# Zero-filling two scratch buffers in slices inside the causal attention, with key and query loads two groups later

## The chip, the cores and the metric

The kernel runs on one core of a Trainium2 chip. TensorE (PE), VectorE (DVE), ScalarE (ACT), GpSimd (POOL) and SyncE (SP) each run their own instruction stream and meet at semaphores. A transfer is issued from one engine's queue, here mostly SP's (q1) and ACT's (q10), and is carried out by the core's 16 DMA engines. The metric is device time in microseconds of one execution, the median of the runs.

## The reference

Four layers of cross-attention and feed-forward work on x of shape (4, 512, 512). The change touches the second attention, which is causal, has 16 heads of 32 and ends in an output projection:

```python
    def _L1_xattn_ref(q, latent_kv, Wq, Wkv_expand, Wout):
        ...
        scores = jnp.einsum('bhqd,bhkd->bhqk', qh, kh) * inv_sqrt_d
        causal = jnp.tril(jnp.ones((sq, sk), dtype=bool))
        scores = jnp.where(causal, scores, jnp.finfo(scores.dtype).min)
        attn = jax.nn.softmax(scores, axis=-1)
        out = jnp.einsum('bhqk,bhkd->bhqd', attn, vh)
        out = out.transpose(0, 2, 1, 3).reshape(b, sq, H)
        return out @ Wout.T
```

Two later mixtures of experts (in the second and the third layer) scatter token rows into DRAM scratch tensors, `gathered1` (2048 rows of 512 floats, 4 MB) and `gathered2` (6144 rows, 12 MB). Slots to which no token goes must read as zero, so both are filled with zeros once, and so is one row of `answers1`. Only that fill, and the loads of the causal attention, are affected by the change.

## The kernel before

`build_program` runs one stage after another; each stage is a block in which every engine has its own program, and a block ends for all engines together. The causal attention is `stage_attend_causal`, and the projection behind it is `stage_project`.

The attention works on 32 groups (`GROUPS`), each one batch and two heads. A group needs a query tile `qT` and a key tile `kT`. SP loads them with six DMAs (`load`, L1237), each of 2 x 32 rows of 2 KB, that is 128 KB: high and low parts, for products in split precision. The value tile comes over ACT's queue with two DMAs of 64 KB in pieces of 128 bytes (`load_values`, L1351). There are 8 buffers of each (`SLOTS`).

The softmax needs the maximum of each row before the exponentials, so PE computes the scores twice:

1. `scores` (L1280, with the mask at L1281) of group s + 3 (`LEAD` = 3), which DVE reduces to maxima (L1397). DVE splits and transposes them (`split_maxima`, L1410).
2. SP writes the transposed maxima to DRAM (`send_max`, L1242, `tops<-at_across`), waits until they have landed, and reads them back into two extra rows of `qT` (`put_max`, L1251, `at_qT<-tops`, two DMAs).
3. `scores_T` (L1293) of group s uses those rows, so that the maximum is already subtracted; ACT takes the exponential (L1367), POOL masks the diagonal, PE multiplies by the values (L1306), ACT moves the result (L1360), PE turns it (L1311) and DVE divides (L1415, L1418).

One turn of this is a "slot" s. In slot s PE does `scores_T` of group s and `scores` of group s + 3, interleaved. SP does, in this order, `send_max` and `put_max` of group s + 2 and then `load` of group s + 6 (`AHEAD` = 6). ACT ends its slot with the value load of group s + 6. Before slot 0, SP loads six groups and then sends and puts the maxima of groups 0 and 1; PE does the scores of groups 0 to 2. The order of each engine's program is fixed by the code; only semaphores tie the engines together. SP's program has no second thread: whatever it waits for holds up everything behind it.

`stage_project` turns the attention's result and multiplies it by the output weights, 16 row tiles in a row (PE L1826, L1836; DVE L1879, L1873; ACT L1862; POOL L1815). Its SP program loads the weights (L1794), waits for them, and then calls `clear_slots`, which issues three DMAs (L2639, L2640) and waits until all have landed.

Of the kernel before, what the change touches and what calls it, by code (L numbers as in the profile page):

```python
# [6 lines left out]
ALU = mybir.AluOpType  # L7
# [7 lines left out]
P = 128  # L15
B, S, D = 4, 512, 512
DC = D // P
TB = S // P
NT = B * TB
N = B * S  # L20
DMA = 16
EXPERTS1, CAP1 = 4, N // 4
EXPERTS2, TOP2 = 8, 2
BLOCK2 = 256
# [4 lines left out]
def row(t, i):  # L29

    return t[:, bass.ds(i, 1), :].rearrange("p o f -> p (o f)")
# [1102 lines left out]
        stage_norm(k, nm, xT=xT, joined=room, woven=Woven)  # L1134


def stage_attend_causal(k, nm, q_parts, k_parts, values, tops, y_g, factor):


    HD, H, PARTS = HEAD1, 2, 3  # L1140
    USED = PARTS * HD
    PAIRS = H * TB
    RING, SLOTS, LEAD, AHEAD = PAIRS, 8, 3, 6
    OW = P // H
    ROUND = GROUPS // B
    ROUNDS = (GROUPS - 1 - AHEAD) // ROUND
    LOADS, PUTS = 2 * PARTS, H
    FIRST, LAST, MOVE, RES = (5, 7), (0, 2), 2, 5
    MASKED = -1e30
# [2 lines left out]
    with stage_room(k) as room:  # L1152
# [22 lines left out]

        def all_slots(engine, slot):

            slot(0, 0, 0, AHEAD)
            with engine.Fori(0, ROUNDS) as j:
                for r in range(ROUND):  # L1180
                    slot(ROUND * j + r + 1, r + 1, j, AHEAD)
            for s in range(ROUND * ROUNDS + 1, GROUPS):
                slot(s, s - ROUND * ROUNDS, ROUNDS, GROUPS - 1 - s)

# [42 lines left out]
        @block.sync  # L1227
        def _(sp):

            def load(place, j):  # L1230

                b, n = batch_piece(place, j)
                r, tokens = place % SLOTS, bass.ds(b * S, S)
                for tile, (hi, lo), order in ((qT[r], q_parts, (0, 1, 0)), (kT[r], k_parts, (0, 0, 1))):
                    for i, src in enumerate((hi, lo)[o] for o in order):
                        rows = src[n * H * HD:(n + 1) * H * HD, tokens].rearrange("(h d) t -> d h t", h=H)
                        sp.dma_start(tile[i * HD:(i + 1) * HD, :, :].bitcast(F32), rows).then_inc(landed[r], DMA)  # L1237

            def send_max(place, g):

                sp.wait_ge(max_turned, g + 1)
                sp.dma_start(tops[place % 4, :, :], across[place % 2][:, :]).then_inc(max_out, DMA)  # L1242

            def put_max(place, g):

                r = place % SLOTS
                sp.wait_ge(max_out, DMA * (g + 1))
                rows = tops[place % 4, :, :].rearrange("(b h o t) i -> h o t b i", b=TB, h=2 * H, o=2)
                for h in range(H):
                    dst = qT[r][USED:USED + 2, h, :].bitcast(F32).rearrange("o (t b i) -> o t b i", t=TB, b=TB)  # L1250
                    sp.dma_start(dst, rows[h]).then_inc(put[r], DMA)  # L1251

            sp.wait_ge(keys_cleared, SLOTS)
            for g in range(AHEAD):
                load(g, 0)
            for g in range(2):
                send_max(g, g)
                put_max(g, g)

            def slot(s, place, j, ahead):  # L1260
                if ahead >= 2:
                    send_max(place + 2, s + 2)
                    put_max(place + 2, s + 2)
                if ahead >= AHEAD:
                    load(place + AHEAD, j)

            all_slots(sp, slot)

        @block.tensor
        def _(pe):  # L1270
# [70 lines left out]
        @block.scalar  # L1341
        def _(act):
            act.sem_inc(exped, 2)
            act.wait_ge(consts, CONSTS)

            def load_values(place, j):

                b, n = batch_piece(place, j)
                for h in range(H):
                    rows = values[bass.ds(b * S, S), (n * H + h) * HD:(n * H + h + 1) * HD].rearrange("(t p) d -> p t d", p=P)  # L1350
                    act.dma_start(vals[place % SLOTS][:, :, h, 0:HD], rows).then_inc(v_landed[place % SLOTS], DMA)  # L1351

            for g in range(AHEAD):
                load_values(g, 0)

            def move_res(g):
                act.wait_ge(valued, RING + PAIRS * (g + 1))
                if not is_first(g):
                    act.wait_ge(turned_res, g)
                act.activation(resT[:, :], res[:, :], ACT.Copy).then_inc(res_moved, 1)  # L1360

            def slot(s, place, j, ahead):
                for n in range(PAIRS):
                    width = S - n // H * P
                    act.wait_ge(scoredT, PAIRS * s + n + 1)
                    act.wait_ge(valued, PAIRS * s + n + 1)
                    act.activation(probs[n][:, 0:width], scoreT[turn_of(n)][:, 0:width], ACT.Exp, scale=factor).then_inc(exped, 1)  # L1367
                    if n == MOVE and not is_first(s):
                        move_res(s - 1)
                if ahead >= AHEAD:  # L1370
                    load_values(place + AHEAD, j)

            all_slots(act, slot)
            move_res(GROUPS - 1)

# [393 lines left out]
            add(GROUPS - 1, GROUPS - 1 - ROUND * ROUNDS, ROUNDS)  # L1769


def stage_project(k, nm, q_g, weights, beside):

    PIECES = q_g.shape[1] // B
    with stage_room(k) as room:
        ctx, block = room.memory, room.block
        raw, w_hi, w_lo = k.sb(ctx, f"{nm}_raw", [P, DC, D]), k.sb(ctx, f"{nm}_w_hi", [P, DC, D], F32R), k.sb(ctx, f"{nm}_w_lo", [P, DC, D], F32R)
        fed = [k.sb(ctx, f"{nm}_fed{s}", [P, D]) for s in range(2)]  # L1780
# [11 lines left out]
        @block.sync  # L1792
        def _(sp):
            sp.dma_start(raw[:, :, :], weights).then_inc(landed, DMA)  # L1794
            sp.wait_ge(landed, DMA)
            beside(sp)

        @block.scalar
        def _(act):
# [4 lines left out]
        def _(dve):  # L1804
            dve.wait_ge(w_hi_made, 1)
            dve.tensor_tensor(w_lo[:, :, :], raw[:, :, :], w_hi[:, :, :].bitcast(F32), ALU.subtract).then_inc(w_lo_made, 1)

        @block.gpsimd
        def _(pool):
            one = k.ones[:, 0:D // PIECES].rearrange("p (o f) -> p o f", o=1).to_broadcast([P, PIECES, D // PIECES])  # L1810
            with pool.Fori(0, B) as b:
                for t in range(TB):
                    pool.wait_ge(turned, TB * b + t + 1)
                    pool.tensor_tensor(gap[:, t:t + 1], k.ones[:, 0:1], k.ones[:, 0:1], ALU.mult)
                    pool.tensor_tensor(fed[t % 2][:, :].rearrange("p (n f) -> p n f", n=PIECES), place(b, t), one, ALU.mult).then_inc(fed_made, 1)  # L1815

# [47 lines left out]
        @block.vector  # L1864
        def _(dve):
            dve.sem_inc(lo_made, 2)
            dve.sem_inc(taken, 2)

            def take(b, t):
                dve.wait_ge(product, 2 + TB * b + t + 1)  # L1870
                o = out[t % 2][:, :]
                xt = row(k.x, b * TB + t)
                dve.tensor_tensor(xt, xt, o, ALU.add).then_inc(taken, 1)  # L1873

            def body(b, first):
                for t in range(TB):
                    dve.wait_ge(hi_made, TB * b + t + 1)
                    dve.wait_ge(product, TB * b + t + 1)
                    dve.tensor_tensor(lo[t % 2][:, :, :], turned_ps[t % 2][:, :, :], hi[t % 2][:, :, :].bitcast(F32), ALU.subtract)\  # L1879
                       .then_inc(lo_made, 1)  # L1880
                    if t > 0:
                        take(b, t - 1)
                    elif not first:
                        take(b - 1, TB - 1)

            body(0, True)
            with dve.Fori(1, B) as b:
                body(b, False)
            take(B - 1, TB - 1)
# [719 lines left out]
GROUPS = B * 8  # L2609
# [10 lines left out]
def build_program(nc, dram, out):  # L2620
# [4 lines left out]
    with ExitStack() as program:  # L2625
# [6 lines left out]
        zeros = k.sb(early, "zeros", [P, D])  # L2632
        slots_cleared = program.enter_context(nc.semaphore("slots_cleared"))

        def clear_slots(sp):

            for name in ("gathered1", "gathered2"):
                rows = scratch[name].rearrange("(t p) d -> p t d", p=P)
                sp.dma_start(rows, zeros[:, :].rearrange("p (o d) -> p o d", o=1).to_broadcast([P, rows.shape[1], D])).then_inc(slots_cleared, DMA)  # L2639
            sp.dma_start(scratch["answers1"][N:N + 1, :], zeros[0:1, :]).then_inc(slots_cleared, DMA)  # L2640
            sp.wait_ge(slots_cleared, 3 * DMA)

        stage_load(k, zeros)

# [15 lines left out]
        with ExitStack() as ctx:  # L2660
            stage_causal_inputs(k, "n2", dram["wq1"], dram["wkv1"], dram["ctxT"], (scratch["q_hi"], scratch["q_lo"]),
                                (scratch["k1_hi"], scratch["k1_lo"]), (scratch["k_hi"], scratch["k_lo"]), scratch["values1"])
            y_g = k.sb(ctx, "a1_y", [P, GROUPS, TB, 2 * HEAD1])
            stage_attend_causal(k, "at1", (scratch["q_hi"], scratch["q_lo"]), (scratch["k1_hi"], scratch["k1_lo"]), scratch["values1"],
                                scratch["tops"], y_g, 1.0 / np.sqrt(HEAD1))
            stage_project(k, "o1", y_g, dram["wout1"], clear_slots)
        early.close()
        stage_clear(k)
        ctx_g = k.sb(program, "ctx_g", [P, GROUPS, TB, HEAD2])
# [180 lines left out]
```

## Time and profile before

| | |
|---|---|
| median of 3 runs | 3797.1 us (3796.04 to 3799.12) |
| the profiled execution | 3797.1 us, span 3795.3 us |
| busy in the span | PE 3136.6 us (83%), DVE 2296.1, ACT 1812.3, POOL 533.2 |
| mean granted TensorE clock | 0.905 of full speed |
| q1 (SP) | 334.20 MB, 28.7% of 16 engines' span |
| q10 (ACT) | 24.65 MB, 2.2% |
| the causal attention | some 745 to 1040 us of the span |
| the projection | some 1040 to 1104 us |

The span runs from the first to the last instruction; the execution's own time is 1.8 us longer. Since a block ends for all its engines together, a stage costs what its last engine takes. So a change is read in its own stages: who waits there, for whom, and what ends last. The profile's list of the chain that ended last covers only the last part of the span, behind these stages, and says nothing of them.

### The profile page before, as it was taken

The page shows a single profiled execution, that of the slowest core. Times are in us where ns is not written, and L with a number is a line of the kernel's source. Part 1 is how long each engine was busy: PE and PEld are TensorE (multiplying, and loading weights), DVE is VectorE, ACT ScalarE, POOL GpSimd, SP SyncE. Part 2 cuts the span into 40 slices and gives each one's busy share as a digit, 9 for nine tenths or more (in the row PEclk, how much of TensorE's full clock was granted, in tenths as well). Part 3 has the DMA queues.
Part 4 walks back from the last instruction along what each step waited for, and adds up shares of the span by engine and source line. Part 5 has one row for each costly group of instructions (what it writes and reads, how often), then busy time and mean ns, then how long its engine had stood idle before and what let it go on. Part 6 is the DMA issues. An engine that isn't in the chain of part 4 may idle for free. (4 is left out here: it accounts for less than half of the span.)

```text
span 3795.3 us, 60298 instructions
## 1 busy us (share of the span) xinstructions
PE 3136.6 (83%) x15890; PEld 2164.5 (57%) x15894; DVE 2296.1 (60%) x3970; ACT 1812.3 (48%) x3138; POOL 533.2 (14%) x1034
## 2 busy tenths in 40 slices
PE   4339998789872799928889699899898789979998
PEld 2127776645451688823333377888776333337886
DVE  6964445455443333369889454566466789956555
ACT  5553333434430455526677433566433577763343
POOL 2420000034422000040000130122111000010000
PEclk7659998879985899968999899999999799989999
DMA  4324444655361333352121262666543422202233
GB/s 143 137 101 137 138 135 147 244 126 113 80 233 42 122 110 105 105 168 86 48 53 47 76 213 83 208 241 235 182 144 99 132 52 53 55 29 83 94 96 114
DMA packets 259120, 456.43 MB, mean 120 GB/s; under 512 B 90852, under 2 KB 90980, under 8 KB 258450
## 3 DMA queue, kind: packets, MB, share of 16 engines
q1 hardware_dynamic: 191858, 334.20, 28.7%
q0 software_dynamic: 22480, 96.23, 7.4%
q10 hardware_dynamic: 44656, 24.65, 2.2%
q8 instruction: 39, 0.64, 0.1%
q14 instruction: 87, 0.71, 0.1%
HBM read 342.73 MB, written 109.58 MB: 119 GB/s over the span
## 5 line engine op out<-in xcount | busy, mean ns | idle before, releaser
L1701 DVE TENSOR_REDUCE at_maxima<-psum 128x1 f32<-128x512 f32 (+1 forms) x768 | 613.5, 860 | 55.3 <-PE psum L1602 53.7
L1680 ACT ACTIVATE at_probs<-psum 128x512 f32<-128x512 f32 x1024 | 528.7, 604 | 235.5 <-PE psum L1618 227.2
L1618 PE MATMUL psum<-at_qT,at_kT 50*128 50x512 f32 x1024 | 384.7, 456 | 94.3 <-ACT at_probs L1680 53.5
L585 PE MATMUL psum<-f_xT_hi,ffn_w_hi 128*128 x1024 | 406.8, 397 | 9.9 <-DVE ffn_w_lo L498 2.2
L585 PE MATMUL psum<-f_xT_lo,ffn_w_hi 128*128 x1024 | 405.8, 396 | 0.0
L1602 PE MATMUL psum<-at_kT,at_qT 48*128 48x512 f32 x1024 | 388.1, 481 | 10.0 <-DVE at_maxima L1701 7.7
L1618 PEld LDWEIGHTS psum<-at_qT,at_kT 50*128 50x128 f32 x1024 | 173.8, 190 | 386.4 <-ACT at_probs L1680 286.7
L1631 PE MATMUL psum<-at_probs,at_vals 128*32 128x512 f32 x2048 | 280.8, 621 | 0.0
L602 PE MATMUL psum<-ffn_w_hi,ffn_hid_hi 128*128 128x512 f32 x768 | 269.2, 391 | 1.3 <-ACT ffn_hid_hi L648 1.3
L393 PE MATMUL psum<-ident,n_normed 128*128 128x128 f32 x512 | 103.0, 372 | 199.4 <-ACT n_normed L356 158.8
L490 ACT ACTIVATE ffn_w_hi<-ffn_w_raw 128x512 fp32r<-128x512 f32 x262 | 161.4, 633 | 155.9 <-PE psum L607 99.7
L585 PEld LDWEIGHTS psum<-f_xT_hi,ffn_w_hi 128*128 128x128 f32 x1024 | 193.9, 189 | 56.7 <-issue 12.2
L498 DVE TENSOR_TENSOR ffn_w_lo<-ffn_w_raw,ffn_w_hi 128x512 fp32r<-128x512 f32 x262 | 176.5, 686 | 76.5 <-ACT ffn_w_hi L490 76.4
L585 PEld LDWEIGHTS psum<-f_xT_lo,ffn_w_hi 128*128 128x128 f32 x1024 | 193.9, 189 | 44.4
L393 PEld LDWEIGHTS psum<-ident,n_normed 128*128 128x128 f32 x512 | 85.7, 194 | 217.1 <-issue 147.6
L607 PE MATMUL psum<-ffn_w_hi,ffn_hid_lo 128*128 128x512 f32 x768 | 205.4, 389 | 0.7 <-DVE ffn_hid_lo L692 0.7
L585 PE MATMUL psum<-f_xT_hi,ffn_w_lo 128*128 x512 | 202.0, 394 | 0.0
L604 PE MATMUL psum<-ffn_w_lo,ffn_hid_hi 128*128 128x512 f32 x512 | 199.5, 390 | 0.0
L1602 PEld LDWEIGHTS psum<-at_kT,at_qT 48*128 48x128 f32 x1024 | 176.1, 195 | 28.5 <-DVE at_maxima L1701 22.5
L688 DVE TENSOR_TENSOR n_normed<-n_normed,psum 128x512 f32<-128x512 f32 (+1 forms) x88 | 60.4, 687 | 204.6 <-ACT n_normed L645 204.2
L1367 ACT ACTIVATE at_probs<-psum 128x512 f32<-128x512 f32 (+3 forms) x256 | 103.8, 440 | 153.9 <-PE psum L1293 153.2
L692 DVE TENSOR_TENSOR ffn_hid_lo<-n_normed,ffn_hid_hi 128x512 fp32r<-128x512 f32 x128 | 88.6, 692 | 139.9 <-ACT n_normed L653 91.6
(381 smaller groups left out, 6806.3 us busy)
## 6 DMA issues: line engine op xcount, KB each, us to landing
ffn_w_raw<-in_stream SPq DMA_DIRECT2D x262, 256.0 KB, 2.8
ffn_w_hi<-quantized SPq DMA_DIRECT2D x66, 512.0 KB, 3.5
ffn_w_hi<-quantized SPq DMA_DIRECT2D x65, 256.0 KB, 3.1
at_qT<-q_hi SPq DMA_DIRECT2D x256, 64.0 KB, 2.2
ffn2a_w_raw<-in_shared2a SPq DMA_DIRECT2D x26, 512.0 KB, 3.6
ffn2b_w_raw<-in_shared2b SPq DMA_DIRECT2D x26, 512.0 KB, 3.6
qz_raw<-in_stream SPq DMA_DIRECT2D x17, 768.0 KB, 4.3
quantized<-qz_quant POOLq DMA_DIRECT2D x16, 768.0 KB, 3.5
```

What stands on the lines that cost most here:

```text
L393: mm = pe.transpose(turned_ps[u][:, c, :], normed[u][:, c * P:(c + 1) * P], k.ident[:, :])
L490: act.activation(hi[slot][:, :], raw[slot][:, :], ACT.Copy).then_inc(made, 1)
L498: dve.tensor_tensor(lo[slot][:, :], raw[slot][:, :], hi[slot][:, :].bitcast(F32), ALU.subtract).then_inc(made, 1)
L585: mm = pe.matmul(hid_ps[h][s][0:n, :], wt[s][:, w], xt[:, c, bass.ds(b * S, S)], start=(c == 0 and i == 0), stop=(c == DC - 1 and i == len ...
L602: pe.matmul(out[t][:, :], hid_hi[s][0:n, tok], w2_hi[s][0:n, :], start=first, stop=False)
L604: pe.matmul(out[t][:, :], hid_hi[s][0:n, tok], w2_lo[s][0:n, :], start=False, stop=False)
L607: mm = pe.matmul(out[t][:, :], hid_lo[s][0:n, t * P:(t + 1) * P], w2_hi[s][0:n, :], start=False, stop=last)
L1602: mm = pe.matmul(score[n % 4][:, :], qT[r][half(par, USED), jj, t * P:(t + 1) * P], kT[r][half(par, USED), :], start=True, stop=True)
L1618: pe.matmul(scoreT[turn_of(n)][:, :], kT[r][half(h % 2, USED + 2), t * P:(t + 1) * P], qT[r][half(h % 2, USED + 2), h // 2, :], start=True ...
L1631: pe.matmul(res[h * OW:(h + 1) * OW, :], vals[place % 2][:, t, :], probs[n % RING][:, :], start=(t == 0), stop=(t == TB - 1), tile_positio ...
L1680: act.activation(probs[n % RING][:, :], scoreT[turn_of(n)][:, :], ACT.Exp, scale=factor).then_inc(exped, 1)
L1701: dve.tensor_reduce(maxima[:, h:h + banks, t], scores, AX.X, ALU.max).then_inc(maxed, 1)
```

## The change

Two things are changed.

First, `AHEAD` = 6 becomes `LEAD + 1` = 4. Four groups, not six, are loaded before the first slot, and slot s loads group s + 4, for the keys and queries on SP and for the values on ACT. The number of buffers stays at 8.

Second, the zero fill leaves `stage_project` and its SP queue, and goes into `stage_attend_causal` on ACT's queue, in 32 slices. At the end of each slot ACT issues a slice of `gathered1` (128 pieces of 1 KB) and one of `gathered2` (384 pieces of 1 KB), together 0.5 MB; the single row of `answers1` goes out in slot 0. SP waits for all of them at the end of the attention stage. The projection's SP program is then only the load of its weights.

`stage_project` also gains parameters that are not used here (`joined`, `rows_made`, `between`, `onto_x=True`), which leave its instructions as they were.

```diff
-def stage_attend_causal(k, nm, q_parts, k_parts, values, tops, y_g, factor):
+def stage_attend_causal(k, nm, q_parts, k_parts, values, tops, y_g, factor, clear_slots, slots_cleared):
...
-    RING, SLOTS, LEAD, AHEAD = PAIRS, 8, 3, 6
+    RING, SLOTS, LEAD = PAIRS, 8, 3
...
-            for g in range(AHEAD):
+            for g in range(LEAD + 1):
                 load(g, 0)
...
-                if ahead >= AHEAD:
-                    load(place + AHEAD, j)
+                if ahead > LEAD:
+                    load(place + LEAD + 1, j)
 
             all_slots(sp, slot)
+            sp.wait_ge(slots_cleared, (2 * GROUPS + 1) * DMA)
...
-                if ahead >= AHEAD:
-                    load_values(place + AHEAD, j)
+                if ahead > LEAD:
+                    load_values(place + LEAD + 1, j)
+                clear_slots(act, s)
...
             sp.dma_start(raw[:, :, :], weights).then_inc(landed, DMA)
-            sp.wait_ge(landed, DMA)
-            beside(sp)
...
-        def clear_slots(sp):
+        def clear_slots(act, s):
 
-            for name in ("gathered1", "gathered2"):
-                rows = scratch[name].rearrange("(t p) d -> p t d", p=P)
-                sp.dma_start(rows, zeros[:, :].rearrange("p (o d) -> p o d", o=1).to_broadcast([P, rows.shape[1], D])).then_inc(slots_cleared, DMA)
-            sp.dma_start(scratch["answers1"][N:N + 1, :], zeros[0:1, :]).then_inc(slots_cleared, DMA)
-            sp.wait_ge(slots_cleared, 3 * DMA)
+            for name, count in (("gathered1", N // GROUPS), ("gathered2", (BLOCKS2 + 1) * BLOCK2 // GROUPS)):
+                part = count * D // P
+                src = zeros[:, 0:D // 2].rearrange("p (o d) -> p o d", o=1).to_broadcast([P, 2 * part // D, D // 2])
+                dst = scratch[name][bass.ds(s * count, count), :].rearrange("r d -> (r d)").rearrange("(p c d) -> p c d", p=P, d=D // 2)
+                act.dma_start(dst, src).then_inc(slots_cleared, DMA)
+            if isinstance(s, int) and s == 0:
+                act.dma_start(scratch["answers1"][N:N + 1, :], zeros[0:1, :]).then_inc(slots_cleared, DMA)
```

In SP's order, this is the piece of the difference just ahead of the first maxima of the attention stage. `at_qT`, `at_kT` are the tiles, `q_hi` and so on their DRAM sources, `tops` the maxima in DRAM, `at_across` the transposed maxima.

```order
-L1237 DMA at_qT<-q_hi 32x2x512
-L1237 DMA at_qT<-q_lo 32x2x512
-L1237 DMA at_qT<-q_hi 32x2x512
-L1237 DMA at_kT<-k_hi 32x2x512 x2
-L1237 DMA at_kT<-k_lo 32x2x512
 L1242 DMA tops<-at_across 128x32
 L1251 DMA at_qT<-tops 2x16x32 x2
```

The loads of one group (six DMAs) are taken out here, and those of a second one just above, so that the first maxima stand behind 24 loads and no longer behind 36.

In ACT's order, this is the end of a slot in the loop of the attention stage, before the change: the last exponentials (L1367), the two value loads (L1351), and the first exponential of the next slot.

```order
L1367 ACTIVATE at_probs<-psum 128x128 x2
L1351 ISA
L1351 DMA at_vals<-values 128x4x32
L1351 ISA
L1351 DMA at_vals<-values 128x4x32
L1365 ISA
L1367 ACTIVATE at_probs<-psum 128x512
```

And the same place with the change, where the lines are one further down and L2649 is the fill:

```order
L1368 ACTIVATE at_probs<-psum 128x128 x2
L1352 ISA
L1352 DMA at_vals<-values 128x4x32
L1352 ISA
L1352 DMA at_vals<-values 128x4x32
L2649 ISA
L2649 DMA gathered<-zeros 128x256
L2649 ISA
L2649 DMA gathered<-zeros 384x1x256
L1366 ISA
L1368 ACTIVATE at_probs<-psum 128x512
```

Two DMAs now stand between the value loads and the first exponential of the next slot. In the loop SP's own order reads the same before and after; only which group its loads fetch is another.

## Rows read from the trace of the kernel before

**Rows 1.** Waits, 740 to 1040 us: us in total, times, longest.
```profile
PE psum L1293 <- DMA at_qT<-tops: 19.6, 9, 7.5
```

**Rows 2.** Timeline, transposes of the maxima (L1410): start, duration, what.
```profile
792.71 0.21 DVE L1410 STREAM_TRANSPOSE at_across<-at_split 128x32 f32<-128x32 f32 x1
805.24 0.21 DVE L1410 STREAM_TRANSPOSE at_across<-at_split 128x32 f32<-128x32 f32 x1
...
898.84 0.21 DVE L1410 STREAM_TRANSPOSE at_across<-at_split 128x32 f32<-128x32 f32 x1
907.55 0.21 DVE L1410 STREAM_TRANSPOSE at_across<-at_split 128x32 f32<-128x32 f32 x1
...
1019.90 0.21 DVE L1410 STREAM_TRANSPOSE at_across<-at_split 128x32 f32<-128x32 f32 x1
```

**Rows 3.** Timeline, SP's queue, 896 to 914 us, one slot.
```profile
905.28 1.26 SPq L1251 DMA_DIRECT2D at_qT<-tops  x2
906.75 0.32 SPq L1237 DMA_DIRECT2D at_qT<-q_hi  x1
...
909.55 0.35 SPq L1242 DMA_DIRECT2D tops<-at_across  x1
913.89 1.26 SPq L1251 DMA_DIRECT2D at_qT<-tops  x2
```

**Rows 4.** Timeline, PE and ACT around the same slot.
```profile
899.88 0.50 PE L1293 MATMUL psum<-at_qT,at_kT 98*128 98x512 f32 x1 [1.44 <-DMA at_qT<-tops]
...
906.34 1.12 ACTq L1351 DMA_DIRECT2D at_vals<-values  x2
```

**Rows 5.** Timeline, another slot, 839 to 849 us.
```profile
840.03 0.94 ACTq L1351 DMA_DIRECT2D at_vals<-values  x2
...
841.30 0.60 ACT L1367 ACTIVATE at_probs<-psum 128x512 f32<-128x512 f32 x1 [1.13 <-PE psum L1293]
...
842.82 0.32 SPq L1237 DMA_DIRECT2D at_qT<-q_hi  x1
...
848.59 1.26 SPq L1251 DMA_DIRECT2D at_qT<-tops  x2
```

**Rows 6.** Landing times of the key and query loads (L1237).
```profile
DMA to landing us min/median/max: 2.4/3.5/8.4
```

**Rows 7.** Timeline, start of the attention stage.
```profile
768.15 0.21 DVE L1410 STREAM_TRANSPOSE at_across<-at_split 128x32 f32<-128x32 f32 x1
...
773.20 0.42 SPq L1242 DMA_DIRECT2D tops<-at_across  x1
...
775.16 0.33 PE L1281 MATMUL psum<-at_mask,at_ident 128*128 128x128 bf16 x1
...
780.25 1.44 SPq L1251 DMA_DIRECT2D at_qT<-tops  x2
782.99 0.79 PE L1293 MATMUL psum<-at_qT,at_kT 98*128 98x512 f32 x1 [7.50 <-DMA at_qT<-tops]
```

**Rows 8.** Timeline, tail of the attention stage.
```profile
1020.14 0.32 SPq L1242 DMA_DIRECT2D tops<-at_across  x1
1021.55 1.25 SPq L1251 DMA_DIRECT2D at_qT<-tops  x2
...
1035.86 0.45 ACT L1367 ACTIVATE at_probs<-psum 128x128 f32<-128x128 f32 x2 [0.93 <-PE psum L1293]
```

**Rows 9.** Windows: stretch, length, busy PE, PEld, DVE, ACT, POOL, PEclk, DMA share, GB/s.
```profile
799.00:802.00 3.00, 3.00 (x12) 1.59 (x11) 1.41 (x3) 1.27 (x4) 1.30 (x6) 0.50 0.60 160
...
958.00:960.00 2.00, 2.00 (x9) 0.95 (x6) 0.00 (x0) 0.00 (x0) 0.00 (x0) 0.50 0.50 120
```

**Rows 10.** Windows of the projection stage, and the fill's first issue.
```profile
1060.00:1070.00 10.00, 10.00 (x52) 8.27 (x51) 4.42 (x7) 1.97 (x4) 4.47 (x7) 1.00 1.03 387
...
1090.00:1100.00 10.00, 10.00 (x51) 8.27 (x50) 4.55 (x7) 1.80 (x3) 1.94 (x3) 1.00 0.00 1
```

**Rows 11.** Timeline, SP's queue in the projection stage.
```profile
1044.70 4.78 SPq L2639 DMA_DIRECT2D gathered<-zeros  x2
```

More of the change, by code:

```diff
@@ L1142, in stage_attend_causal @@
     PAIRS = H * TB
-    RING, SLOTS, LEAD, AHEAD = PAIRS, 8, 3, 6
+    RING, SLOTS, LEAD = PAIRS, 8, 3
     OW = P // H
     ROUND = GROUPS // B
-    ROUNDS = (GROUPS - 1 - AHEAD) // ROUND
+    ROUNDS = (GROUPS - 1 - LEAD - 1) // ROUND
     LOADS, PUTS = 2 * PARTS, H
@@ L1176, in all_slots @@
         def all_slots(engine, slot):
-            slot(0, 0, 0, AHEAD)
+            slot(0, 0, 0, LEAD + 1)
             with engine.Fori(0, ROUNDS) as j:
                 for r in range(ROUND):
-                    slot(ROUND * j + r + 1, r + 1, j, AHEAD)
+                    slot(ROUND * j + r + 1, r + 1, j, LEAD + 1)
             for s in range(ROUND * ROUNDS + 1, GROUPS):
@@ L1351, in load_values @@
                     act.dma_start(vals[place % SLOTS][:, :, h, 0:HD], rows).then_inc(v_landed[place % SLOTS], DMA)
-            for g in range(AHEAD):
+            for g in range(LEAD + 1):
                 load_values(g, 0)
@@ L1769, in _, with stage_project @@
             add(GROUPS - 1, GROUPS - 1 - ROUND * ROUNDS, ROUNDS)
-def stage_project(k, nm, q_g, weights, beside):
+def stage_project(k, nm, q_g, weights, onto_x, joined=None, rows_made=None, between=None):
     PIECES = q_g.shape[1] // B
-    with stage_room(k) as room:
+    with stage_room(k, joined) as room:
         ctx, block = room.memory, room.block
@@ L1806, in _ @@
             dve.tensor_tensor(w_lo[:, :, :], raw[:, :, :], w_hi[:, :, :].bitcast(F32), ALU.subtract).then_inc(w_lo_made, 1)
+        if between is not None:
+            between()
         @block.gpsimd
@@ L1813, in _ @@
                     pool.wait_ge(turned, TB * b + t + 1)
+                    if rows_made is not None:
+                        pool.wait_ge(rows_made[0], TB * b + t + 1 + rows_made[1])
                     pool.tensor_tensor(gap[:, t:t + 1], k.ones[:, 0:1], k.ones[:, 0:1], ALU.mult)
@@ L1871, in take @@
                 o = out[t % 2][:, :]
-                xt = row(k.x, b * TB + t)
-                dve.tensor_tensor(xt, xt, o, ALU.add).then_inc(taken, 1)
+                if onto_x:
+                    xt = row(k.x, b * TB + t)
+                    dve.tensor_tensor(xt, xt, o, ALU.add).then_inc(taken, 1)
+                else:
+                    dve.tensor_copy(place(b, t), o.rearrange("p (n f) -> p n f", n=PIECES)).then_inc(taken, 1)
             def body(b, first):
@@ L2664, in build_program @@
             stage_attend_causal(k, "at1", (scratch["q_hi"], scratch["q_lo"]), (scratch["k1_hi"], scratch["k1_lo"]), scratch["values1"],
-                                scratch["tops"], y_g, 1.0 / np.sqrt(HEAD1))
-            stage_project(k, "o1", y_g, dram["wout1"], clear_slots)
+                                scratch["tops"], y_g, 1.0 / np.sqrt(HEAD1), clear_slots, slots_cleared)
+            stage_project(k, "o1", y_g, dram["wout1"], onto_x=True)
         early.close()
```

## The prediction

> **What bounds the kernel now.** I read the page's busy shares, then windows over the two stages that the change touches, then the waits of the attention stage, and last the timelines of SP's queue and of DVE's transposes, since SP's program is what the diff rearranges.
>
> In the projection stage the zero fill costs nothing. It is issued at 1044.70 [rows 11] and keeps the DMA engines full (share 1.03, 387 GB/s) while PE is busy 10.00 of 10 us; in 1090 to 1100 the DMA engines are idle (0.00) and PE is still busy 10.00 of 10, with the same number of matmuls, 52 and 51 [rows 10]. So PE ends the stage well after the fill has landed, and the fill doesn't slow it.
>
> The attention stage has two regimes. From the transpose at 805.24 to the one at 898.84 there are 13 slots, at 93.6 / 13 = 7.20 us each [rows 2]: that is PE's own pace. After that PE waits for the maxima that SP reads back, 19.6 us in 9 waits [rows 1], and a slot is longer (907.55 - 898.84 = 8.71 us [rows 2]). The reason is SP's own loop: reading back starts at 905.28 and again at 913.89, 8.61 us later [rows 3]. Its parts are 1.47 us for the two read-backs, 2.80 us for six loads, and 4.34 us from the issue of the next maxima (909.55) to their landing (913.89). On an empty queue that landing takes 1021.55 - 1020.14 = 1.41 us [rows 8]; here the maxima stand behind 768 KB of loads in the same queue. SP lags by more than a slot: the maxima transposed at 898.84 are only sent at 909.55 [rows 2, 3]. PE can bear that lag because two groups of loads more lie ahead, and because maxima are wanted two slots after they are made.
>
> **The change part by part.**
>
> *Fill out of the projection:* 0 us, hidden behind PE as above. Bounds -1 to +1.
>
> *Start of the stage:* SP issues 36 loads before the first maxima. These are ready at 768.15 + 0.21, are sent at 773.20, land at 780.25, and PE starts slot 0 at 782.99, after 7.50 us idle [rows 7]. With 24 loads, 12 fewer at 2.80 / 6 = 0.47 us [rows 3], SP is free at 773.20 - 5.6 = 767.6, and the sending comes at 768.4, right when the maxima are ready. They still have loads ahead of them, so I take the 4.34 us of rows 3 and not 1.41. Landing is then 772.8, read back by 775.5, and PE, which finishes its first scores at 775.16 + 0.33 [rows 7], starts slot 0 at about 776.3. Gain 6.7 us; bounds 4 and 7.5, which is the whole idle time.
>
> *Loads two groups later:* this makes a new ring. PE in slot p needs the loads of group p + 3. Before, SP issued them in its slot p - 3; now in its slot p - 1, behind the send and read-back of group p + 1. So: scores of group p + 3 -> transpose -> SP sends, waits, reads back -> loads of group p + 5 -> PE's scores in slot p + 2. Once round is two slots. The terms:
> - from PE's start to the transpose done, 907.55 + 0.21 - 899.88 = 7.9 us [rows 2, 4];
> - sending and landing, now on a drained queue, 1.41 [rows 8], and 0.1 for the semaphore;
> - read-back, 1.47 [rows 3];
> - from the first load's issue until the queue is drained, read off the maxima that stand right behind: 848.59 - 842.82 = 5.8 us when the value loads went before (840.03) [rows 5], 913.89 - 906.75 = 7.1 us when they run beside them [rows 3, 4].
>
> The sum is 7.9 + 1.5 + 1.5 + 5.8 to 7.1 = 16.7 to 18.0, or 8.35 to 9.0 us a slot. It replaces 7.95 us, the mean of 27 slots from 805.24 to 1019.90 [rows 2]. Before, SP's lag was paid from a stock of loaded groups over the first 13 slots; now there is no stock, and PE is on the ring from the start.
>
> A lower bound: a load lands in 2.4 to 3.5 us after its issue when little stands ahead [rows 6], and the last of six is issued some 2.3 us after the first. That gives 4.7 for the last term, 15.6 for the ring and 7.8 us a slot.
>
> For the same term the Trainium skill ("DMA: Bandwidth & Descriptors", Anatomy of one DMA) says that a DMA costs about 2 us fixed and then its bytes at 436 GB/s. For six loads issued over 2.8 us that would be an estimate of 4.9 us, and a slot near 7.9; rows 3 and 5 have 7.1 and 5.8, and I go by them.
>
> *The slices:* 16.8 million bytes at 387 GB/s [rows 10] are 43 us, which agrees with an issue at 1044.70 and idle engines from 1090 on [rows 10, 11]; a 32nd is 1.4 us of all 16 engines in each slot. The pieces are 1 KB and no longer 2 KB, which the trace does not show for zeros; if the number of pieces counts and not the bytes, it is 2.8. ACT issues them right after its value loads, some 1 us after 906.34 [rows 4], so they meet the maxima on their way or the loads behind them. The ring takes two slots and passes one to two slices. Fully hidden they add 0; one slice at 1.4 adds 0.7 to a slot; two at 1.4 add 1.4. I take one slice, 0.7. What the Trainium skill says in the same page (Issuing engines are not separate DMA queues) is that transfers from any engine run on the same 16 DMA engines and interleave. By it, ACT's queue is no way round.
>
> *ACT's issue time:* two more DMAs, 0.94 us by the value loads (840.03 to 840.97). The next exponential starts at 841.30 [rows 5], so 0.33 us are free and 0.6 a slot would show at PE's pace. On the ring every second slot waits over 1 us anyway, and I take 0; at worst 0.3 a slot, 8 us.
>
> *End of the stage:* the last slice is issued after 1035.86 + 0.45 [rows 8], and SP waits for it; a slice's issue and transfer, some 3 us, end about where the stage does, near 1040, so 0 to 1 us.
>
> Sum: a slot of 8.7 (the middle of the ring without slices) + 0.7, less 0.2 because slices leave the maxima's landing partly free, is 9.2. 27 x (9.2 - 7.95) = +33.8; start -6.7; end +1: +28 us. The profiled execution took 3797.1 us, which is the median too, so no correction: 3825 us.
>
> TensorE's clock is left at zero in this sum. It stood at 0.50 through the start, with slots of 805.24 - 792.71 = 12.53 us [rows 2, 9]. Without the idle 7.50 us it may rise earlier, worth up to 5 us; and with more waiting it may fall again, as at 958 [rows 9], each time some 5 us (one slot at 12.5 for one of 7.2).
>
> **The rivals.**
>
> 1. *Ring as forecast, slices hidden* between the loads, since the engines' share in the stage leaves room. 8.7 a slot: +20 - 6.7 = +13, 3811 us. For it: a ring with waits has drained moments. Against: ACT's slot ends just when SP sends.
> 2. *Slices in full, or the clock falls.* 9.8 to 10.3 a slot: +50 to +63, less 6.7, or the forecast with four to six falls of the clock: 3845 to 3860. For it: the clock fell in the waits of the second regime. Against: PE's own 7.2 us of work still fill over three quarters of a 9.2 us slot.
> 3. *Faster: the loads are in time.* If six loads land in 4.7 us, the ring gives 7.8 a slot, below the 7.95 of now; 27 x -0.15 = -4, start -6.7: 3786 us. It decides at a ring of 15.9 us, i.e. a load term under 5.0 us. Against: both slots read above have more, though there SP was issuing with no pause between.
> 4. *No change:* the start's gain and an earlier clock, 12 us, pay for a ring of 8.35 with hidden slices (+11): 3797 us.
>
> **How the numbers follow.** The forecast has a chance of 0.45 (3816 to 3838), rival 1 0.19, rival 2 0.20, rival 3 0.07, rival 4 0.09. What this kernel's measurement can tell from no change is 0.2%, 7.6 us. Rival 4 and a little of rivals 1 and 3 lie within it: 0.11; faster 0.06; slower 0.83. The range goes from 3800 to 3862: it leaves out rivals 3 and 4 and the far end of rival 2.
>
> **What would show it.** In the changed profile: the matmuls of the scores wait on DMAs of `at_kT` or `at_qT<-q`, over 20 us in all, in about every second slot, and the waits on `at_qT<-tops` shrink to some us. Transposes alternate between a short gap and one above 10 us, mean 9.2. Slot 0 starts near 776. The projection stage is as long as before, with idle DMA engines. I am wrong if the transposes keep 7.20 us through the middle of the stage, if the waits stay with `tops`, or if the projection gets shorter.

## The result, and the profile after

The changed kernel took 3851.16 us (median of 4, 3848.49 to 3873.94) against 3796.57 us for the kernel before (median of 4 runs of the same session), a ratio of 1.0156 with a 95% interval of 1.0117 to 1.0196. It is slower, by 55 us between the medians (the ratio alone gives 59), where 28 were forecast. The profiled execution took 3850.08 us with a span of 3848.2 us, 52.9 us more than before.

| from the profiles | before | after |
|---|---|---|
| span | 3795.3 us | 3848.2 us |
| mean granted TensorE clock | 0.905 | 0.898 |
| q1 (SP) | 334.20 MB | 317.42 MB |
| q10 (ACT) | 24.65 MB | 41.43 MB |
| slot 0 starts (first `scores_T`) | 782.99 | 774.87 |
| transpose of group 4 | 805.24 | 798.50 |
| transpose of group 31 | 1019.90 | 1080.23 |
| weights of the projection issued | 1039.88 | 1100.60 |
| router weights issued, right behind the projection | 1106.11 | 1167.17 |

The account of the 52.9 us: the first slots -6.7, the 27 slots between the transposes of groups 4 and 31 +67.1 (281.7 for 214.7 us), the tail of the stage +0.4, the projection +0.3, and -8.2 behind it. That last part lies in stages with the same instructions in both kernels: the first maxima of the next attention stage were sent 62.3 us later, and the last of the last attention stage 55.2 us later. No cause was sought for it; executions of the kernel before differ among themselves by more (3781.55 to 3812.11 us on one chip). So the loss is in the slots.

The waits of the attention stage in the changed profile (line waited for: us in total, times, longest):

```profile
PE psum L1281 <- DMA at_kT<-k_lo: 57.4, 15, 19.9
PE psum L1294 <- DMA at_qT<-tops: 1.3, 1, 1.3
```

Where 19.6 us in 9 waits stood on the maxima [rows 1], 1.3 us are left; instead PE waits for the loads 14 times besides the one at the start (19.9), 37.5 us in all, 13 of them 2.3 to 3.3 us long and one 0.9. That is the predicted exchange. But 37.5 us of new waits for 12.1 us of old ones (19.6 less the 7.5 at the start, which the slots do not hold) explain +25 us and not +67. The windows over the 27 slots, before and after, show where the rest is (stretch, length, busy PE, PEld, DVE, ACT, POOL, PEclk, DMA share, GB/s):

```profile
805.24:1019.90 214.66, 202.61 (x1189) 112.26 (x1187) 126.16 (x351) 101.09 (x243) 91.11 (x432) 0.96 0.49 107
798.50:1080.23 281.73, 245.12 (x1188) 131.78 (x1186) 129.57 (x351) 102.06 (x243) 91.16 (x432) 0.81 0.55 138
```

For the same matmuls (1189 and 1188) PE is busy for 245.1 us where it was busy for 202.6. Of the +67.1 us, 24.6 are idle time and 42.5 are longer matmuls, at a mean granted clock of 0.81 where it was 0.96.

The transposes of the maxima, one per slot (start, duration), answer to [rows 2]:

```profile
847.14 0.21 DVE L1412 STREAM_TRANSPOSE at_across<-at_split 128x32 f32<-128x32 f32 x1
860.54 0.21 DVE L1412 STREAM_TRANSPOSE at_across<-at_split 128x32 f32<-128x32 f32 x1
867.86 0.21 DVE L1412 STREAM_TRANSPOSE at_across<-at_split 128x32 f32<-128x32 f32 x1
880.71 0.21 DVE L1412 STREAM_TRANSPOSE at_across<-at_split 128x32 f32<-128x32 f32 x1
```

Gaps of 13.4, 7.3 and 12.9 us: two slots take 20.2 to 20.7 us here, and 20.9 in the mean of the 27. A slot in which PE waits 2.5 us is not 2.5 but some 6 us longer than 7.2. The timeline of SP's queue shows one turn of the ring:

```profile
860.78 0.35 SPq L1242 DMA_DIRECT2D tops<-at_across  x1
862.60 1.26 SPq L1251 DMA_DIRECT2D at_qT<-tops  x2
864.07 0.32 SPq L1237 DMA_DIRECT2D at_qT<-q_hi  x1
...
880.94 0.35 SPq L1242 DMA_DIRECT2D tops<-at_across  x1
```

and the timeline of PE the rest of it:

```profile
867.29 0.50 PE L1294 MATMUL psum<-at_qT,at_kT 98*128 98x512 f32 x1
870.25 0.50 PE L1281 MATMUL psum<-at_kT,at_qT 96*128 96x512 f32 x1 [2.46 <-DMA at_kT<-k_lo]
...
872.75 0.52 PE L1281 MATMUL psum<-at_kT,at_qT 96*128 96x384 f32 x1
...
882.43 0.34 PE L1281 MATMUL psum<-at_kT,at_qT 96*128 96x384 f32 x1
```

Sending to landing 862.60 - 860.78 = 1.8 us, read-back 1.5, first load issued to PE's start 870.25 - 864.07 = 6.2, PE's start to the end of the transpose 880.71 + 0.21 - 870.25 = 10.7. In the kernel before, the same stretch, from the first matmul of the scores, began here:

```profile
900.22 0.39 PE L1280 MATMUL psum<-at_kT,at_qT 96*128 96x512 f32 x1
```

It ended with the transpose at 907.55 + 0.21 [rows 2]: 7.5 us. The same matmul (128 x 384, L1281) takes 0.52 us behind the wait and 0.34 a slot later. The windows say why:

```profile
867.29:870.25 2.96, 0.50 (x4) 0.19 (x2) 0.55 (x3) 0.60 (x1) 0.23 (x3) 1.00 1.07 233
870.25:877.00 6.75, 6.75 (x27) 3.91 (x29) 3.35 (x6) 2.92 (x6) 2.35 (x11) 0.60 0.56 151
```

In the wait the granted clock is 1.00 (2.4 GHz); in the 6.75 us behind it the mean is 0.60, so for most of them it is 0.50 (1.2 GHz). Over all slots it is 0.81. PE waits, then works at half speed in the very stretch on which the ring stands, and so the ring is 3.1 us longer. Over the 6.75 us behind each of the 13 long waits the mean clock is 0.50 to 0.65. The Trainium skill ("TensorE: Matmul & The Clock Gate", HAM oscillation — how this bites in real kernels) says that a kernel whose rounds of matmuls are each followed by a wait for a DMA can lose the full clock anew in every round, so that each round starts at half rate. By that rule the trace agrees, with 0.81 over the slots and a fall in nearly every pair.

The trace of the kernel before already held this. Two of its waits on the maxima, with the windows behind them:

```profile
933.88 0.50 PE L1293 MATMUL psum<-at_qT,at_kT 98*128 98x512 f32 x1 [1.79 <-DMA at_qT<-tops]
951.22 0.50 PE L1293 MATMUL psum<-at_qT,at_kT 98*128 98x512 f32 x1 [2.39 <-DMA at_qT<-tops]
...
933.88:940.63 6.75, 6.75 (x42) 4.04 (x44) 3.72 (x9) 3.71 (x9) 2.89 (x14) 1.00 0.57 123
951.22:957.97 6.75, 6.75 (x28) 3.92 (x30) 3.35 (x6) 3.53 (x7) 2.61 (x12) 0.65 0.42 112
```

Its six waits of 0.4 to 1.8 us in the slots were each followed by 6.75 us at 1.00; the two longest, 2.39 and 2.98 us, by a mean of 0.65 and 0.56, in slots of 12.7 and 14.3 us. The prediction's pair of 2 x 9.2 = 18.4 us, for 14.4 us of PE's own work, implies waits of some 4 us, which are of the longer kind.

The projection, of which the prediction said that nothing would come back:

```profile
1150.00:1160.00 10.00, 10.00 (x52) 8.26 (x51) 4.56 (x7) 2.15 (x4) 2.88 (x4) 1.00 0.00 0
```

The DMA engines are idle now where they moved 387 GB/s [rows 10], and PE does the same 52 matmuls in 10 us.

### The profile page after: what moved, and what is told of

The parts are those of the page before. It is cut to its first block and busy times, and to the rows that moved or that the text cites. A ratio compares the mean times of both kernels' runs of the same rounds, so it can differ in the third digit from the quotient of the medians.

```text
span 3848.2 us, 60456 instructions
## 1 busy us (share of the span) xinstructions
PE 3172.0 (82%) x15890; PEld 2181.3 (57%) x15894; DVE 2300.5 (60%) x3970; ACT 1812.8 (47%) x3138; POOL 534.9 (14%) x1034
## 3 DMA queue, kind: packets, MB, share of 16 engines
q1 hardware_dynamic: 183632, 317.42, 26.5%
q10 hardware_dynamic: 62066, 41.43, 3.6%
## 5 line engine op out<-in xcount | busy, mean ns | idle before, releaser
L585 PEld LDWEIGHTS psum<-f_xT_hi,ffn_w_hi 128*128 128x128 f32 x1024 | 194.5, 190 | 58.0 <-issue 13.2
L1399 DVE TENSOR_REDUCE at_maxima<-psum 128x1 f32<-128x512 f32 (+3 forms) x256 | 117.9, 487 | 117.6 <-PE psum L1282 114.9
```

Of the source, the lines that this page charges most:

```text
L585: mm = pe.matmul(hid_ps[h][s][0:n, :], wt[s][:, w], xt[:, c, bass.ds(b * S, S)], start=(c == 0 and i == 0), stop=(c == DC - 1 and i == len ...
```

## The experiments

Two things were open: which of the two changes costs, and whether the lower clock is a cause of the long ring or goes along with it. Ratios are to the kernel before, run beside it on the same chip. A profile is of one execution; where mean slots are given, they are over the 27 slots as above (7.95 us before, 10.43 with the change).

**1. Later loads alone, slices alone.** The first is the kernel before with

```diff
-    RING, SLOTS, LEAD, AHEAD = PAIRS, 8, 3, 6
+    RING, SLOTS, LEAD, AHEAD = PAIRS, 8, 3, 4
```

> The kernel before with AHEAD = 4 alone; the zero fill stays in the projection. Ring theory with the clock (the loads of group s + 4 close a ring over two slots, every wait in it lets TensorE's clock fall for some 7 us, and that lengthens the ring): PE waits on at_kT in every second slot, pairs of slots near 19.6 us (the changed kernel's 20.4 less some 0.8 for the slices), in all 3836 to 3845 us. Ring without a lasting fall of the clock: pairs of 16.7 to 17.5, 3803 to 3815. Rival, the slices are the cost: within 4 us of the kernel before, 3793 to 3801.

Measured: 3853.69 us, ratio 1.016 (1.0119 to 1.0200), all of the change's loss, and above the 3836 to 3845 that I expected. The profiled execution was the fastest of the four (3832.88 us, mean slot 9.50), and it shows the ring at two paces. Its transposes early and late in the stage:

```profile
840.57 0.21 DVE L1410 STREAM_TRANSPOSE at_across<-at_split 128x32 f32<-128x32 f32 x1
847.77 0.21 DVE L1410 STREAM_TRANSPOSE at_across<-at_split 128x32 f32<-128x32 f32 x1
860.97 0.21 DVE L1410 STREAM_TRANSPOSE at_across<-at_split 128x32 f32<-128x32 f32 x1
...
1003.30 0.21 DVE L1410 STREAM_TRANSPOSE at_across<-at_split 128x32 f32<-128x32 f32 x1
1011.21 0.21 DVE L1410 STREAM_TRANSPOSE at_across<-at_split 128x32 f32<-128x32 f32 x1
1020.08 0.21 DVE L1410 STREAM_TRANSPOSE at_across<-at_split 128x32 f32<-128x32 f32 x1
```

and the windows of those two pairs:

```profile
838.00:858.00 20.00, 17.28 (x90) 9.54 (x88) 9.56 (x26) 7.79 (x18) 6.78 (x32) 0.84 0.39 96
1003.00:1020.00 17.00, 15.08 (x89) 8.18 (x89) 9.41 (x27) 7.43 (x18) 6.71 (x32) 1.00 0.48 111
```

Two slots take 20.4 us where the clock falls (0.84) and 16.8 us where it stays (1.00), in one execution of one kernel, for the same work (90 and 89 matmuls). 16.8 is the lower end of the ring as it was worked out, 16.7. Where the clock falls, the pair is 20.4 with no slice in it; the 19.6 that I expected was too low.

The second is the changed kernel with `AHEAD` put back to 6:

```diff
-            for g in range(LEAD + 1):
+            for g in range(AHEAD):
                 load(g, 0)
...
-                if ahead > LEAD:
-                    load(place + LEAD + 1, j)
+                if ahead >= AHEAD:
+                    load(place + AHEAD, j)
```

> The changed kernel with AHEAD = 6 again: only the slices of the fill on ACT's queue. Ring theory: no wait on at_kT; the slices stand between the maxima and lengthen SP's own loop from 8.6 us towards 9.5, so waits on at_qT<-tops grow and begin earlier: 3810 to 3825. Rival, the slices are the cost: near the changed kernel, 3840 to 3855. If slices are hidden in the gaps: 3795 to 3800.

Measured: 3797.43 us, ratio 1.0018 (0.9994 to 1.0042). No wait on `at_kT` after the first, as expected, but the 14 us or more that I expected from a longer loop of SP did not come; the time is that of slices hidden in the gaps:

```profile
PE psum L1281 <- DMA at_kT<-k_lo: 22.1, 1, 22.1
PE psum L1294 <- DMA at_qT<-tops: 16.8, 6, 7.5
...
DMA to landing us min/median/max: 1.5/3.7/8.1
```

The maxima land after 3.7 us in the median, as against 3.6 before, and PE waits for them no more than before. Its mean slot is 8.08 us. So the rival "the slices are the cost" falls, and so does my price of 0.7 us a slot. The loss comes with the later loads alone.

**2. The clock as a cause.** The changed kernel with matmuls of no use (identity times ones into a score bank that is overwritten right after) in front of PE's wait:

```diff
-            def scores(g, place, j, n):
+            def scores(g, place, j, n, filler=0):
...
                 if n == 0:
+                    if filler:
+                        pe.wait_ge(maxed, PAIRS * g + n + 1)
+                        for _ in range(filler):
+                            pe.matmul(score[0][:, 0:P], k.ident[:, :], k.ones[:, :], start=True, stop=True, skip_group_check=True)
                     pe.wait_ge(landed[r], LOADS * DMA * (use(place, j) + 1))
...
-                        scores(s + LEAD, place + LEAD, j, n)
+                        scores(s + LEAD, place + LEAD, j, n, filler=FILLER)
```

With 16 of them:

> The changed kernel with 16 extra matmuls of 128x128 (identity times ones, overwritten afterwards) on PE ahead of its wait for the loads in each slot that computes scores, some 2 us of work placed in the 2.5 us wait. The output is the same. Theory that the clock's fall after each wait carries most of the loss: the clock stays at 1.00, PE's part of the ring goes from 10.7 back to 7.9 us, pairs from 20.4 to about 17.7, and the time to 3812 to 3825. Rival, only the transfers set the ring: pairs stay at 20.4 or grow by up to 2, 3850 to 3880.

Measured: 3858.87 us, ratio 1.0183 (1.0139 to 1.0228). The time lies in the range of the rival, but this one told nothing on the question, because it was mis-sized. From 800 to 1030 us:

```profile
800.00:1030.00 230.00, 230.00 (x1622) 162.99 (x1620) 99.33 (x276) 79.66 (x193) 71.65 (x340) 1.00 0.51 136
```

PE is busy 230 of 230 us at a clock of 1.00, and every slot takes 10.78 us: 7.2 and 16 x 0.22 = 3.6. I had put in 2 us by my own estimate, and it was more than the wait to be filled. It did show that neither wait nor lower clock is left when PE has work. With 6 of them:

```diff
-    FIRST, LAST, MOVE, RES, FILLER = (5, 7), (0, 2), 2, 5, 16
+    FIRST, LAST, MOVE, RES, FILLER = (5, 7), (0, 2), 2, 5, 6
```

> The changed kernel with 6 in place of 16 extra matmuls (1.3 us, since each of the 16 took 0.22) ahead of PE's wait for the loads. The output is the same. PE's own pace is then 7.2 + 1.3 = 8.5 us a slot, a pair 17.1; the ring without a fall of the clock is 16.7 to 17.7. Theory that waits cost twice, once as waits and once as a lower clock after them: the clock stays at 1.00, slots of 8.5 to 8.9 us, 3800 to 3815. Rival, the transfers alone set the ring: pairs stay at 20.4, 3845 to 3860.

Together with it the changed kernel ran again on the same chip:

> The changed kernel itself, on the same chip as the three others, so that they can be set against it: 3845 to 3860, pairs of slots of 20.4 us with the clock at 0.50 for some 7 us in each, as in its first profile.

Measured: with 6 extra matmuls 3814.68 us, ratio 1.0084 (1.0056 to 1.0113); the changed kernel again 3867.09 us, 1.0189 (1.0162 to 1.0216), above the 3845 to 3860 that I expected. More work on PE makes the kernel 52 us faster by the medians, and 40 us by the ratios. The windows of the one with the extra work,

```profile
800.00:1030.00 230.00, 223.84 (x1442) 140.83 (x1440) 119.57 (x335) 95.03 (x230) 85.93 (x410) 1.00 0.63 165
```

and of the changed kernel's second profile:

```profile
800.00:1030.00 230.00, 197.06 (x930) 105.65 (x929) 101.18 (x274) 80.46 (x191) 71.48 (x338) 0.78 0.54 136
```

At 1.00 the mean slot is 9.04 us, a little above the 8.5 to 8.9 expected; at 0.78 it is 10.95. Both kernels issue the same transfers in the same order. The rival, that the transfers alone set a ring of 20.4 us, falls.

**3. The ring itself.** If the loads are late because they stand behind the landing and the read-back of the maxima, then moving them in front of these, or one slot earlier, must open the ring. First, one slot earlier: the kernel with the slices alone, and in it

```diff
-    RING, SLOTS, LEAD, AHEAD = PAIRS, 8, 3, 6
+    RING, SLOTS, LEAD, AHEAD = PAIRS, 8, 3, 5
```

> The changed kernel with AHEAD = 5, so that the loads for PE's slot p + 1 are issued in SP's slot p - 1 and one more slot of slack lies in the ring (three slots for 25 us). Ring theory: the ring asks 25 / 3 = 8.4 us at most, which is no more than SP's own loop, so at_kT waits all but vanish: 3792 to 3810. Rival, any shortening of the stock of loaded groups costs in proportion: half way, 3815 to 3830.

Measured: 3788.72 us, ratio 1.0005 (0.9987 to 1.0023).

```profile
PE psum L1281 <- DMA at_kT<-k_lo: 30.9, 12, 20.3
```

Apart from the first wait, 10.6 us in 11 are left of 37.5 us in 14. One more group in stock takes nearly all of the loss away, and not half of it. In its profile the mean slot is 8.22 us; the clock still fell in three of the 27 slots (14.0, 11.9 and 12.8 us). Second, the changed kernel with nothing but SP's order changed:

```diff
                 if ahead >= 2:
                     send_max(place + 2, s + 2)
-                    put_max(place + 2, s + 2)
                 if ahead > LEAD:
                     load(place + LEAD + 1, j)
+                if ahead >= 2:
+                    put_max(place + 2, s + 2)
```

> The changed kernel (AHEAD = 4, slices on ACT's queue) with SP issuing the loads of group s + 4 between the sending and the reading back of the maxima of group s + 2. That takes the landing (1.8 us) and the read-back (1.5 us) out of the ring: 7.9 + 0.3 + 6.2 = 14.4, which is two slots at PE's own 7.2. Ring theory: no waits to speak of, clock 1.00, 7.2 to 7.4 us a slot, 3765 to 3785. Rivals: if AHEAD = 4 is too late in any order, 3830 to 3850; if the slices hold up the loads, pairs of 16 and 3795 to 3810.

Measured: 3780.03 us, ratio 0.9971 (0.9958 to 0.9985). With `AHEAD` = 4 and all slices in place it is a little faster than the kernel before. The waits,

```profile
PE psum L1282 <- DMA at_kT<-k_lo: 29.1, 14, 19.8
```

and the transposes of three slots:

```profile
925.76 0.21 DVE L1413 STREAM_TRANSPOSE at_across<-at_split 128x32 f32<-128x32 f32 x1
933.73 0.21 DVE L1413 STREAM_TRANSPOSE at_across<-at_split 128x32 f32<-128x32 f32 x1
940.93 0.21 DVE L1413 STREAM_TRANSPOSE at_across<-at_split 128x32 f32<-128x32 f32 x1
```

The pair is 15.2 us and not the 14.4 that I expected, so waits of 9.3 us in 13 are left (0.7 each), and in the profiled execution, the slowest of the ten (3800.08 us), the clock fell in two slots (12.6 and 13.2 us). Its mean slot is 8.03 us, where 7.2 to 7.4 were expected and 10.43 stood with the old order. The median lies in the range expected of the ring.

**4. A version faster than both.** The kernel before with the same order of SP (send, load, read back), `AHEAD` = 6, the fill in the projection, and at the start four groups, the maxima of groups 0 and 1, then two groups:

```diff
-            for g in range(AHEAD):
+            for g in range(LEAD + 1):
                 load(g, 0)
             for g in range(2):
                 send_max(g, g)
                 put_max(g, g)
+            for g in range(LEAD + 1, AHEAD):
+                load(g, 0)
...
                     send_max(place + 2, s + 2)
-                    put_max(place + 2, s + 2)
                 if ahead >= AHEAD:
                     load(place + AHEAD, j)
+                if ahead >= 2:
+                    put_max(place + 2, s + 2)
```

> The kernel before (AHEAD = 6, fill in the projection) with SP's order changed: in each slot send the maxima, issue the loads, then wait and read back, so that the maxima no longer stand behind the previous loads; and at the start four groups, maxima 0 and 1, then the other two groups. If SP's own loop is what bounds the second regime of the kernel before, its part falls from 8.6 to some 5 us and PE keeps 7.20 us a slot throughout: 27 x 0.75 = 20 us less, and 7 at the start: 3765 to 3777. If the DMA engines' work bounds it, nothing but the start changes: 3788 to 3792.

Measured: 3770.69 us, ratio 0.9943 (0.9918 to 0.9967), and once more on another chip:

> The kernel that was faster than both (send the maxima, issue the loads, read back; AHEAD = 6; fill in the projection) on another day and with more rounds: 0.991 to 0.997 of the kernel before, slots of 7.20 us and a clock of 1.00 throughout the attention stage.

Measured: 3768.43 us, ratio 0.9932 (0.9906 to 0.9959). SP's queue over one slot, from the first of the two:

```profile
856.47 0.35 SPq L1242 DMA_DIRECT2D tops<-at_across  x1
857.03 0.32 SPq L1237 DMA_DIRECT2D at_qT<-q_hi  x1
...
859.31 0.38 SPq L1237 DMA_DIRECT2D at_kT<-k_lo  x1
859.81 1.26 SPq L1251 DMA_DIRECT2D at_qT<-tops  x2
863.66 0.35 SPq L1242 DMA_DIRECT2D tops<-at_across  x1
```

The maxima go ahead of the loads and have landed when the loads are issued, so SP is done at 861.07, 4.6 us after it began, and waits for PE until 863.66. What bounded the second regime of the kernel before [rows 3] is gone: the 27 slots take 985.63 - 791.41 = 194.2 us, 7.19 each, where they took 7.95 [rows 2]. In the second profile they took 7.19 again, at a clock of 1.00 throughout; only the slot before them was still long (12.33 us), as in the kernel before (12.53), where the first profile had 7.32.

**5. What a slice costs at a steady clock.** The kernel with the later loads alone, with the 6 extra matmuls of experiment 2 in it:

```diff
-                        scores(s + LEAD, place + LEAD, j, n)
+                        scores(s + LEAD, place + LEAD, j, n, filler=6)
```

> AHEAD = 4 with the 6 extra matmuls and without the slices (the fill stays in the projection), to price the slices where the clock is steady; the output is the same. Against the same kernel with slices (3814.7 us, ratio 1.0084, slots near 8.85 us): if one slice stands in the ring at some 0.4 us a slot, slots near 8.6 and a ratio of 1.004 to 1.007; if the slices are free, the same ratio within 0.002. Clock at 1.00 in both.

Measured: 3819.44 us, ratio 1.0070 (1.0048 to 1.0093), against 1.0084 (1.0056 to 1.0113) with slices, on another chip. The intervals overlap, so the times show no price. The profiles, one execution of each, do differ. The same stretch without slices and with them:

```profile
883.00:1011.00 128.00, 127.89 (x833) 80.79 (x833) 69.43 (x194) 55.36 (x134) 50.27 (x240) 1.00 0.45 109
883.00:1011.00 128.00, 125.90 (x810) 79.04 (x809) 66.82 (x185) 53.87 (x130) 48.13 (x230) 1.00 0.64 165
```

Without slices PE is busy throughout and a slot takes 8.54 us; with them it does 810 matmuls in the time of 833, that is 8.79 us a slot. By this estimate a slice costs 0.25 us a slot or 7 us in all, and possibly more, since without slices PE itself sets the pace. The expected price of 0.4 us a slot is neither shown nor excluded.

## Why the prediction was right or wrong

The direction and the ring of loads were right, and the time was in the range; the size was not the forecast one. Two terms missed with opposite sign, and that the measured time came as near as 26 us to the forecast is partly luck: without the slices' term the forecast would have been 13 to 14 us lower.

- *Fill out of the projection: 0.* Right. That stage took 66.2 us before and 66.6 after, from the issue of its weights to that of the router's.
- *Start of the stage: -6.7 us.* The mechanism held. Slot 0 started at 774.87, 8.1 us earlier, just over the bound of 7.5 I had set: PE's first scores also came earlier. PE's wait for the first loads was 19.9 us, and 22.1 in both profiles with six groups loaded first (the kernel before and the one with slices alone). By the transpose of group 4 the gain was 6.7 us; that this is the forecast figure is chance. Sending took place at 766.47 (768.4 forecast), with 5.6 us to landing where 4.34 were taken.
- *The ring.* Right in its place, in its two-slot period, and in who waits for whom. Of its terms, in the turn shown, sending and landing was 1.8 us for 1.5, the read-back 1.5, the loads 6.2 within 5.8 to 7.1. The Trainium skill's figures behind the prediction's 4.9 us for the loads ("DMA: Bandwidth & Descriptors", Anatomy of one DMA) are fitted to DMAs that GpSimd issues; for these, issued by SP, the trace has 6.2 and decides. One reading of the old trace was wrong: the 19.6 us in 9 waits include the 7.5 at the start, so the second regime has 12.1 us in 8. The stock of groups that is missing, and the order that closes the ring, are both shown by experiment.
- *PE's stretch of the ring: 7.9 us.* Wrong. It was 10.7, for 7.5 at a clock of 1.00 (the 7.9 starts 0.3 us early, at `scores_T`). The step that failed is "TensorE's clock is left at zero in this sum". The duration was taken from a slot at a clock of 1.00, behind a wait of 1.44 us [rows 4], and used for slots behind waits of 2.5 us, in which the clock falls nearly each time. I had it as a rival with four to six falls; it fell in nearly every turn of the ring. 3.1 us in each of some 13 turns are 41 us, and the windows have 42.5. That the fall is cause and not company is shown by the six extra matmuls.
- *The slices: 0.7 us a slot, 19 us.* Wrong, too high. Alone they gave a ratio of 1.0018 with an interval that holds 1, and the changed kernel with and without them was the same within its intervals (1.0156 and 1.0189 against 1.0160). The DMA engines' share rose from 0.49 to 0.55 over the slots, though these were longer: the work was there, but little of it in the ring's way. By experiment 5 it was some 0.25 us a slot, an estimate from one execution each.
- *ACT's issue time: 0.* It held up the first exponential of waiting slots (869.35, when `scores_T` had begun at 867.29), under PE's longer wait for loads (until 870.25). The experiment with slices alone, 0.2% and possibly nothing, bounds it too.
- *End of the stage: +1 us.* Measured +0.4.
- *The rivals.* Rival 3 (the loads are in time) fell by the waits, and rival 4 (no change) with it. Rival 1 had the slices right, but not the time, for want of the clock. Rival 2 held the right time. It joined slices in full and falls of the clock, and only the second half of it was real.

The sum with the terms of the turn shown: 1.8 + 1.5 + 6.2 + 10.7 = 20.2 us (from transpose to transpose, 880.71 - 860.54, it is 20.2 too), 10.1 a slot; 27 x (10.1 - 7.95) = 58, start -7: +51 us. That turn is one of the shorter ones. The measured mean is 10.43, so the slots lost 67 us, and 60 with the start; the span grew by 53 because of the -8.2 us in later stages, whose cause is open.

## What to carry to other kernels

Before a prefetch is shortened, write down the ring that it closes: which result must be there before the queue can issue the load that the next round of the same work needs, over how many slots. A queue that waits for a landing should first issue what does not depend on it; here that one swap of order, with four groups (ratio 0.9971), did better than two more groups in stock with the old order (1.0018), the slices being in both. And price a wait on TensorE twice: its own length, and the half-speed stretch behind it, above all where that stretch is on the same ring.

## What the runs showed of the hardware that was not expected

- Waits of 2.3 to 3.3 us, once every two slots, were each followed by a lower clock (mean 0.50 to 0.65 over 6.75 us), while the waits of 1.44, 1.72 and 1.79 us in the kernel before were followed by 1.00. The length of the wait is not all: of two waits of 1.93 us in the profile of the later loads alone, one was followed by 0.64 and one by 1.00. The same ring in one execution took 20.4 us a turn with the fall and 16.8 without.
- Adding 6 x 0.22 us of work of no use to each slot that computes scores took 52 us off the median (3867.09 to 3814.68 us).
- 16.8 million bytes of zeros from a second queue, beside 768 KB of loads per slot and with the DMA engines at a share of 0.67 (slices alone, 800 to 1030 us; 0.48 in the kernel before, 800 to 1020 us), changed the median landing of the maxima from 3.6 to 3.7 us. Where the maxima found SP's queue drained, the slices did lengthen it: from 1.8 us (later loads alone) to 2.4 (the changed kernel).
